# Constant products on TensorE ahead of its waits, in a message-passing kernel on one core

## The chip, the cores and the metric

The kernel runs on one core of a Trainium2 chip. A core has TensorE (matrix products, PE in the profile; its weight loads are PEld), VectorE (DVE), ScalarE (ACT), GpSimd (POOL), the queue engine SyncE (SP) and 16 DMA engines. The metric is the device time of one execution in microseconds (us); less is better.

## The reference

A graph has 100000 nodes with 48 features each and 25000 edges, sorted by their target row. Four layers follow one another; each adds its result to x and normalizes each row (mean and variance over the 48 features).

```python
edge_index = jnp.stack([src, dst])
x = _layernorm(x + _L0_gnn_ref(x, edge_index, edge_weight))   # 10 times: h = 0.9 * segment_sum(norm * h[col], row) + 0.1 * x
x = _layernorm(x + _L1_gnn_ref(x, src, dst, edge_weight, W1, b1))   # segment_sum(w * x[col]) @ W1 + b1
x = _layernorm(x + _L2_gnn_ref(x, edge_index, W2, b2))   # relu(segment_sum(norm * x[col]) @ W2.T + b2)
x = _layernorm(x + _L3_gnn_ref(...))   # gated messages, segment_sum, division, own layernorm with gamma and beta
```

What matters here is the segment sum over the sorted edges, which is done again and again: ten times in the first layer, once in each of the other three. Only rows with an edge need the long way; the dense rest needs the four normalizations alone.

## The kernel before

**Tiling.** The edges are padded to 196 tiles of 128. 14 tiles make a chunk (u is 0 or 1 for the two chunks of a body), two chunks make a body, and 7 bodies hold all edges. An early part (up to about 1116 us) counts, ranks and sorts the edges, gathers node rows and builds `same`, a table of 128 x 128 matrices, one for each tile, that says which edges share a target row.

**The part that the change touches** starts at about 1116 us. It runs 41 bodies: 7 of the kind FIRST (the first pass, `peeled`), then 9 passes over two bodies each (8 STEP and one LAST; the run-time number of bodies, `nb`, is 2 in this data), with a side body before, between and behind them (5 SIDE1, then 5 SIDE3), and at the end LAYER1, LAYER2 and LAYER3 with two bodies each. The kinds LAYER1, LAYER2 and SIDE1 multiply by a weight matrix and are called THROUGH.

**One chunk on TensorE** (`pe_body`, lines from 1929) has five pieces:
- `tail(u)` (L1943 for THROUGH, L1945 otherwise) waits for the message of the chunk (`s_msg`, VectorE L1467) and sums each tile's last segment: 14 products in float32. The profile shows a float32 product as two records, so 28.
- `rows(u, 0)` (L1953 for THROUGH, L1955 otherwise) waits for a copy that ScalarE makes (`s_aggt`, L1072 or L1074) and for VectorE to be done with the banks of the last body (`s_out`). It is the first half of the tiles, 14 records.
- `carried(u)` (L1961) waits for `s_state` from VectorE (`carry`, L1489 to L1494) and makes a small product that VectorE turns into `cm` (`spread`, L1505, waits for it).
- `rows(u, 1)` is the second half of the tiles; for THROUGH it also waits for `cm` (`s_cm`).
- `complete(u)` (L1968) waits for `s_cm` and `s_conts`, adds what is carried over from earlier tiles and signals `s_agg`. VectorE goes on in `finish` (L1538 for FIRST, L1555 for STEP and LAST, L1552 and L1565 for SIDE1 and LAYER1, L1568 for LAYER2, L1572 for SIDE3 and LAYER3).

The order on TensorE is `tail(0)`, `rows(0,0)`, `carried(0)`, `rows(0,1)`, `complete(0)`, `tail(1)`, `rows(1,0)`, `carried(1)`, `rows(1,1)`, `complete(1)`, then the next body. Every engine's order is written out by hand, and each engine runs its list in order.

**What lies beside it.** In FIRST, VectorE mixes each chunk with the normalizations of edge rows (`edge_layers`), and it makes the messages of the next body ahead. In the first two bodies of a pass and in the side bodies VectorE mixes the chunks with two units of the dense rest (`dve_pair`: L1609 to L1733). GpSimd gathers the rows of the messages (L677), 28 gathers a body, and in the layers it also scatters results to `out` (L681). SyncE loads and stores the rest in order. The three layers run a plain order (`plain_body`): message, carry, spread, finish, for one chunk after the other.

**Banks.** TensorE writes eight banks: `tail` writes bank 0 (banks 0 to 3 for THROUGH), `carried` writes bank 1 (or a corner of bank 5 + 2u), `rows` and `complete` write banks 4 + 2u and 5 + 2u.

Of the kernel before, what the change touches and what calls it, by code (L numbers as in the profile page):

```python
# [15 lines left out]
P = 128  # L16
# [32 lines left out]
F32, F16, I32 = mybir.dt.float32, mybir.dt.float16, mybir.dt.int32  # L49
# [3 lines left out]
K_ID, K_PART, K_NEXT, K_NEXTT, K_BEFORE, K_DELTA, K_ROW, K_ONE = 0, 128, 135, 263, 391, 519, 519 + CH, 647 + CH  # L53
# [57 lines left out]
def build(nc, node_table, x_dense, edge_table, index_cols, src_cols, edge_rows, cf_in, ch_in, w1, b1, w2t, b2,  # L111
          g1t, gb1, g2t, gb2, embt, adaptt, gamma, beta, out):
    with ExitStack() as ctx:
        def sb(name, shape, dt=F32):
            return ctx.enter_context(nc.sbuf_tensor(name, shape, dt))
# [4 lines left out]
        def sems(name):  # L120

            return [sem(f"{name}{u}") for u in range(2)]
# [22 lines left out]
        cf = sb("cf", [P, K_W])  # L145
# [123 lines left out]
        def bank(b, n=512, parts=P, at=0):  # L269
            return ps[0:parts, b * 512 + at:b * 512 + at + n]  # L270
# [30 lines left out]
        s_aggt, s_conts = sems("s_aggt"), sems("s_conts")  # L301
# [63 lines left out]
        def counted(what, kind, s, nb, j):  # L365

            w = PER_BODY[what].get(kind, 0)
            return j * w + before(what, kind, s, nb) if w else before(what, kind, s, nb)
# [9 lines left out]
        def carried_at(kind, u):  # L378

            return bank(5 + 2 * u, F, CH, STT_AT) if kind in THROUGH else bank(1, XW if kind == FIRST else F, CH, u * XW)  # L380
# [14 lines left out]
        def settled(eng):  # L395


            eng.sem_inc(s_settled, 1)
# [49 lines left out]
        def load_first(eng):  # L448

            return eng.value_load(nb_i[0:1, 1:2], min_val=0, max_val=BODIES - 2)  # L450
# [458 lines left out]
        def _(act):  # L909
# [116 lines left out]
            def square(n):  # L1026

                cen, sq, _, _, buf, _ = ln_chunk
                act.wait_ge(cen, n + 1)
                nc.scalar.activation(buf[:, 1], buf[:, 0], ACT.Square).then_inc(sq, 1)  # L1030

            def root(n, eps=0):
                _, _, var, sd, _, st = ln_chunk
                act.wait_ge(var, n + 1)
                nc.scalar.activation(st[:, 2], st[:, 1], ACT.Sqrt, bias=eps_c[:, eps:eps + 1], scale=1.0 / F).then_inc(sd, 1)
# [116 lines left out]
        def _(dve):  # L1152
# [262 lines left out]
            def center(chain, ln, n, x):  # L1415

                cen, _, _, _, buf, st = ln
                chain.link(v.tensor_reduce(st[:, 0], x, AX_X, ALU.add))
                v.scalar_tensor_tensor(buf[:, 0], st[:, 0].unsqueeze(2).broadcast_to([P, CH, F]), -1.0 / F, x, ALU.mult, ALU.add).then_inc(cen, 1)  # L1419
# [341 lines left out]
        def _(pe):  # L1761
            mm = nc.tensor.matmul
# [163 lines left out]

            a0 = load_first(pe)

            def pe_body(kind, s, j, b, first=False):
                m = counted("body", kind, s, nb, j)  # L1930
                width = XW if kind == FIRST else F

                through = w_sb[:, 1 if kind == LAYER2 else 0, :] if kind in THROUGH else ident[0:width, 0:width]

                def tail(u):

                    pe.wait_ge(s_msg[u], m + 1)
                    settled(pe)
                    for k in range(CH):
                        msg = msg_f[:, u, k * width:(k + 1) * width]  # L1940
                        at = b * (2 * CH * P) + (u * CH + k) * P
                        if kind in THROUGH:
                            ins = mm(ps[0:width, k * P:(k + 1) * P], msg, same[:, bass.ds(at, P)], start=True, stop=True)  # L1943
                        else:
                            ins = mm(bank(0, 1, width, u * CH + k), msg, same[:, bass.ds(at + (P - 1), 1)], start=True, stop=True)  # L1945
                    ins.then_inc(s_tail[u], 1)

                def rows(u, half):

                    for k in range(half * GR, (half + 1) * GR):  # L1950
                        dst = bank(4 + 2 * u + half, width, P, (k % GR) * width)
                        if kind in THROUGH:
                            mm(dst, aggt[:, k * P:(k + 1) * P], through, start=(k % GR == 0), stop=False)  # L1953
                        else:
                            mm(dst, same_s[:, k * P:(k + 1) * P], msg_f[:, u, k * width:(k + 1) * width], start=(k % GR == 0), stop=False)  # L1955

                def carried(u):

                    pe.wait_ge(s_state[u], m + 1)
                    settled(pe)  # L1960
                    mm(carried_at(kind, u), state[0:width, u, 0:CH], through, start=True, stop=True).then_inc(s_stt[u], 1)  # L1961

                def complete(u):
                    pe.wait_ge(s_cm[u], m + 1)
                    pe.wait_ge(s_conts[u], m + 1)
                    settled(pe)
                    for half in range(2):
                        ins = mm(bank(4 + 2 * u + half, GR * width), cont_s[:, u, :],  # L1968
                                 cm[:, u, half * GR * width:(half + 1) * GR * width], start=False, stop=True)
                    ins.then_inc(s_agg[u], 1)  # L1970

                tail(0)
                for u in range(2):
                    pe.wait_ge(s_aggt[u], m + 1)
                    if not first:
                        pe.wait_ge(s_out[u], m)
                    settled(pe)
                    rows(u, 0)
                    carried(u)
                    if kind in THROUGH:  # L1980
                        pe.wait_ge(s_cm[u], m + 1)
                        settled(pe)
                    rows(u, 1)
                    complete(u)
                    if u == 0:
                        tail(1)

            peeled(pe, None, lambda i, first: pe_body(FIRST, 0, i, i, first))
            pe_body(side_kind(0), 0, 0, 0)
            for s in range(STEPS + 1):  # L1990
                kind, t = step_kind(s), s + 1
                with pe.Fori(0, nb) as j:
                    pe_body(kind, s, j, place(a0, j, 0))
                pe_body(side_kind(t), t, 0, t % SIDE)
# [53 lines left out]
```

## Time and profile before

| | us |
|---|---|
| three runs: median (lowest to highest) | 3374.88 (3374.53 to 3379.52) |
| the profiled execution's own time | 3377.1 |
| its span, first to last instruction | 3375.5 |
| of the span, before the touched part | about 1116 |

| engine | busy us | share of the span |
|---|---|---|
| TensorE products (PE) | 1880.4 | 56% |
| VectorE | 2379.4 | 70% |
| ScalarE | 940.6 | 28% |
| GpSimd | 1752.2 | 52% |

The profile is of one execution. "Busy" of TensorE is the union of its records, whose ends are modelled. The mean granted clock of TensorE over the span is 0.641 of full speed; it has two levels, 1.00 (2.4 GHz) and 0.50 (1.2 GHz). In the views, "A <-B" behind an idle time means that A's engine stood idle until B released it.

### The profile page before, as it was taken

Reading aid. Unit: us, or ns where it says so; the run is one execution under the profiler, and the core shown is the slowest. Engines: PE = TensorE matmul, PEld = TensorE weight load, DVE = VectorE, ACT = ScalarE, POOL = GpSimd, SP = SyncE. Lnnn points to the kernel's source line nnn. Section 1 sums busy time; section 2 is a strip of 40 time slices with the busy share of each in tenths; the row PEclk is TensorE's granted clock in tenths of the full one; section 3 lists DMA queues with packets and bytes.
Section 4 is the critical chain, followed back from the end, with each engine's and each line's share of the span. In section 5 each row is a group of like instructions: output and inputs, shape, how many; then the busy total and the mean of one; then the engine's idle time right before and its main releaser. Section 6 shows DMA issues by size and latency. Waiting matters only on the chain.

```text
span 3375.5 us, 45018 instructions
## 1 busy us (share of the span) xinstructions
PE 1880.4 (56%) x13086; PEld 1507.2 (45%) x13086; DVE 2379.4 (70%) x4849; ACT 940.6 (28%) x1914; POOL 1752.2 (52%) x1788
## 2 busy tenths in 40 slices
PE   7997677884888544535554555444344443514211
PEld 6776455554777444434443444333234343413211
DVE  7887888882555777788988989888798887212213
ACT  7775222220111222222322323222222222101000
POOL 7774366766677600043634335353443333777774
PEclk9998788886999555555555555555555555555555
DMA  2342344435332444333223233332323223212100
GB/s 61 76 99 66 95 109 107 105 97 178 81 82 71 104 141 131 115 130 106 76 89 109 85 105 93 100 94 70 100 80 98 74 68 92 73 46 67 31 24 10
DMA packets 258229, 298.67 MB, mean 88 GB/s; under 512 B 152882, under 2 KB 192164, under 8 KB 257958
## 3 DMA queue, kind: packets, MB, share of 16 engines
q1 hardware_dynamic: 164502, 187.61, 19.0%
q0 software_dynamic: 52416, 51.15, 7.8%
q10 hardware_dynamic: 41168, 58.36, 5.2%
q8 instruction: 46, 0.75, 0.1%
q14 instruction: 97, 0.79, 0.1%
HBM read 174.60 MB, written 126.49 MB: 89 GB/s over the span
## 4 chain that ended last, share of the span: by engine, by line
DVE 34%; PE 21%; issue 20%; POOL 13%; DMA 5%; ACT 4%; SPq 1%; DVEq 1%; POOLq 0%; ACTq 0%
POOL shared L677 8%; POOL out L681 5%; PE ps L1774 5%; DVE uns L1616 3%; PE ps L1783 3%; DVE same L1314 3%; PE ps L1790 3%; DVE late L1717 2%; DVE same L1192 2%; PE ps L1880 1%; DVE lns L1424 1%; PE ps L1914 1%; DMA shared<-d_zero 1%; DVE same L1198 1%; PE ps L1910 1%
## 5 line engine op out<-in xcount | busy, mean ns | idle before, releaser
L677 POOL DMA_INDIRECT shared<-d_table,pidx x560 | 624.3, 1115 | 320.6 <-issue 167.3
L1955 PE MATMUL ps<-shared,same_s 128*128 128x48 f32 (+1 forms) x1792 | 411.3, 416 | 264.1 <-ACT same_s L1074 264.1
L1955 PEld LDWEIGHTS ps<-shared,same_s 128*128 128x128 f32 x1792 | 391.6, 330 | 275.9 <-issue 268.3
L677 POOL DMA_INDIRECT shared<-in_node_table,idx x392 | 409.8, 1045 | 132.1 <-issue 118.5
L825 POOL COPY pidx<-ptr 128x14 int32 x48 | 16.4, 341 | 760.8 <-DVE shared L1467 397.8
L1945 PE MATMUL ps<-same,shared 128*48 (+3 forms) x1792 | 156.0, 220 | 448.8 <-DVE shared L1467 448.8
L1945 PEld LDWEIGHTS ps<-same,shared 128*48 128x48 f32 (+1 forms) x1792 | 150.9, 196 | 509.6 <-issue 509.6
L1783 PE MATMUL ps<-same 128*128 128x512 f16 (+1 forms) x1176 | 286.5, 408 | 75.4 <-DVE same L1304 44.7
L1040 ACT ACTIVATE late<-late 128x672 f32<-128x672 f32 x266 | 201.4, 761 | 450.2 <-DVE late L1611 225.0
L1774 PE MATMUL ps<-same 128*128 128x128 f16 x4116 | 247.3, 221 | 15.6 <-issue 9.1
L681 POOL DMA_INDIRECT d_sorted<-shared,idx x196 | 217.1, 1107 | 66.0 <-issue 51.7
L1774 PEld LDWEIGHTS ps<-same 128*128 128x128 f16 x4116 | 237.2, 99 | 30.8 <-issue 27.1
L1968 PE MATMUL ps<-cm,cont_s 14*128 14x336 f32 (+1 forms) x328 | 214.7, 806 | 50.5 <-DVE cm L1505 50.5
L1192 DVE TENSOR_SCALAR same<-cj,early 128x896 f16<-128x896 f16 x588 | 222.4, 449 | 16.7 <-PE ps L1774 16.7
L1616 DVE TENSOR_REDUCE uns<-late 128x14 f32<-128x672 f32 x266 | 215.0, 842 | 24.9 <-ACT late L1040 23.2
L1783 PEld LDWEIGHTS ps<-same 128*128 128x128 f16 x1176 | 126.1, 111 | 220.0 <-issue 121.4
L1030 ACT ACTIVATE late<-late 128x672 f32<-128x672 f32 x74 | 56.4, 762 | 518.7 <-DVE late L1419 497.1
L1943 PE MATMUL ps<-same,shared 128*48 128x128 f32 (+1 forms) x504 | 94.8, 375 | 176.0 <-DVE shared L1467 176.0
L921 ACT ACTIVATE same<-cj,early 128x128 f16<-128x128 f16 x588 | 180.5, 388 | 32.7 <-PE ps L1838 23.9
L1943 PEld LDWEIGHTS ps<-same,shared 128*48 128x48 f32 x504 | 86.7, 180 | 196.7 <-issue 193.3
L1046 ACT ACTIVATE uns<-uns,eps_c 128x14 f32<-128x14 f32 x266 | 81.5, 306 | 276.1 <-DVE uns L1616 274.5
L677 POOL DMA_INDIRECT shared<-d_y,pidx x112 | 125.8, 1123 | 58.5 <-issue 33.4
(246 smaller groups left out, 3920.5 us busy)
## 6 DMA issues: line engine op xcount, KB each, us to landing
same<-d_hilo SPq DMA_DIRECT2D x112, 224.0 KB, 3.7
d_table<-late SPq DMA_DIRECT2D x60, 343.0 KB, 2.4
late<-in_x_dense ACTq DMA_DIRECT2D x28, 672.0 KB, 5.0
out<-late ACTq DMA_DIRECT2D x28, 672.0 KB
shared<-d_y SPq DMA_DIRECT2D x46, 336.0 KB
d_z<-late SPq DMA_DIRECT2D x46, 336.0 KB, 3.4
d_pref<-late SPq DMA_DIRECT2D x42, 343.0 KB
same<-d_src SPq DMA_DIRECT2D x28, 448.0 KB, 4.6
```

Of the source, the lines that this page charges most:

```text
L677: pool.indirect_dma_start(dst, None, table, bass.IndirectOffsetOnAxis(ap=index, axis=0), bounds_check=rows - 1, oob_is_err=False).then_inc ...
L681: pool.indirect_dma_start(table, bass.IndirectOffsetOnAxis(ap=index, axis=0), src, None, bounds_check=rows - 1, oob_is_err=False).then_inc ...
L921: ins = nc.scalar.activation(far16[h][:, k * P:(k + 1) * P], iota, ACT.Abs, bias=lo_n[:, at])
L1040: nc.scalar.activation(usq[:, w], ut[:, w], ACT.Square).then_inc(s_usq, 1)
L1192: ins = v.tensor_scalar(ohh[h][:, k * BINS:(k + 1) * BINS], iota, hi_c[:, bass.ds(first_tile + k, 1)], None, ALU.is_equal)
L1616: v.tensor_reduce(uns[:, 1, w], usq[:, w], AX_X, ALU.add).then_inc(s_uvar, 1)
L1774: ins = mm(ps[:, b * P:(b + 1) * P], ohh[h][:, k * BINS + b * P:k * BINS + (b + 1) * P], ohl[h][:, k * P:(k + 1) * P], start=False, stop=( ...
L1783: ins = mm(ps[:, (2 + 2 * h) * 512 + at:(2 + 2 * h) * 512 + at + w], tab[:, b * P:(b + 1) * P], oht[h][:, b * GC + at:b * GC + at + w], st ...
L1943: ins = mm(ps[0:width, k * P:(k + 1) * P], msg, same[:, bass.ds(at, P)], start=True, stop=True)
L1945: ins = mm(bank(0, 1, width, u * CH + k), msg, same[:, bass.ds(at + (P - 1), 1)], start=True, stop=True)
L1955: mm(dst, same_s[:, k * P:(k + 1) * P], msg_f[:, u, k * width:(k + 1) * width], start=(k % GR == 0), stop=False)
L1968: ins = mm(bank(4 + 2 * u + half, GR * width), cont_s[:, u, :], cm[:, u, half * GR * width:(half + 1) * GR * width], start=False, stop=True)
```

## The change

TensorE gets a helper `idle_work(n, at)`. It makes n products of a constant 128 x 128 matrix with a constant 128 x 256 one, both float16 views of the constants in `cf`, and writes them into the first 256 columns of bank `at`. Nobody reads the result; each bank is written anew afterwards. Four places call it:
- at the head of a body (not in the very first one): 8 products into bank 0;
- ahead of `rows(u, 0)` (not in the very first body): the wait for `s_out` now comes first, then 4 products into bank 4 + 2u, then the wait for `s_aggt`;
- in `carried(u)`, ahead of the wait for `s_state`: 4 products into bank 1;
- in `complete(u)`, ahead of the wait for `s_cm`: 4 products into bank 0.

```diff
+            still_w, still_x = cf[:, K_ROW:K_ROW + P // 2].bitcast(F16), cf[:, K_BEFORE:K_BEFORE + P].bitcast(F16)
+
+            def idle_work(n, at):
+
+                for k in range(n):
+                    mm(bank(at, 2 * P), still_w, still_x, start=True, stop=True)
+
             def pe_body(kind, s, j, b, first=False):
...
                 def carried(u):
 
+                    idle_work(4, 1)
                     pe.wait_ge(s_state[u], m + 1)
...
                 def complete(u):
+                    idle_work(4, 0)
                     pe.wait_ge(s_cm[u], m + 1)
                     pe.wait_ge(s_conts[u], m + 1)
...
+                if not first:
+                    idle_work(8, 0)
                 tail(0)
                 for u in range(2):
-                    pe.wait_ge(s_aggt[u], m + 1)
                     if not first:
                         pe.wait_ge(s_out[u], m)
+                        settled(pe)
+                        idle_work(4, 4 + 2 * u)
+                    pe.wait_ge(s_aggt[u], m + 1)
                     settled(pe)
                     rows(u, 0)
                     carried(u)
```

## Rows read from the trace of the kernel before

**Rows 1.** The page: engines' busy time, and TensorE's granted clock in 40 slices.
```profile
PE 1880.4 (56%) x13086; PEld 1507.2 (45%) x13086; DVE 2379.4 (70%) x4849; ACT 940.6 (28%) x1914; POOL 1752.2 (52%) x1788
...
PEclk9998788886999555555555555555555555555555
```

**Rows 2.** Windows: stretch, length, busy us (count) of PE, PEld, DVE, ACT, POOL, clock, DMA.
```profile
1116.00:1460.00 344.00, 172.01 (x908) 144.56 (x908) 254.33 (x490) 92.80 (x160) 45.97 (x46) 0.51 0.48 137
1460.00:2860.00 1400.00, 661.08 (x3436) 555.68 (x3434) 1207.03 (x1938) 396.67 (x697) 608.45 (x567) 0.52 0.29 88
2860.00:3376.00 516.00, 155.05 (x744) 129.93 (x744) 120.88 (x175) 39.04 (x56) 354.31 (x350) 0.53 0.18 46
```

**Rows 3.** Waits of 1116 to 1460 us: who waited for whom: total us, times, longest.
```profile
DVE cm L1505 <- PE ps L1961: 14.0, 7, 2.3
```

**Rows 4.** Who waited for L1968 in 1460 to 2860 us: total us, times.
```profile
  DVE late L1552: 3.7, 5
```

**Rows 5.** Timeline, FIRST, chunk 0: start, us, engine, line, tiles, count, [idle before].
```profile
1213.93 3.20 PE L1955 MATMUL ps<-shared,same_s 128*128 128x51 f32 x14 [17.82 <-ACT same_s L1074]
1217.06 0.35 PE L1961 MATMUL ps<-cf,state 51*14 51x51 f32 x2
...
1217.45 0.89 DVE L1505 TENSOR_TENSOR cm<-ps,cf 14x714 f32<-14x714 f32 x1 [2.19 <-PE ps L1961]
...
1220.50 2.74 PE L1968 MATMUL ps<-cm,cont_s 14*128 14x357 f32 x4
```

**Rows 6.** Timeline, FIRST, chunk 1 of the same body.
```profile
1234.90 0.33 PE L1961 MATMUL ps<-cf,state 51*14 51x51 f32 x2 [0.33 <-DVE state L1494]
...
1236.32 0.88 DVE L1505 TENSOR_TENSOR cm<-ps,cf 14x714 f32<-14x714 f32 x1
```

**Rows 7.** Float16 products of the early part: timeline, its window, and the chain's piece.
```profile
114.50 5.41 PE L1783 MATMUL ps<-same 128*128 128x512 f16 x14 [1.93 <-DVE same L1198]
...
114.50:119.90 5.40, 5.40 (x14) 1.89 (x14) 2.48 (x7) 0.00 (x0) 4.32 (x5) 0.50 0.40 123
...
131.53 2.67 PE ps L1783 x14
```

**Rows 8.** Timeline, SIDE1, chunk 0 (one of five such bodies).
```profile
1748.47 0.34 PE L1961 MATMUL ps<-w_sb,state 48*14 48x48 f32 x2
...
1748.84 0.84 DVE L1505 TENSOR_TENSOR cm<-ps,cf 14x672 f32<-14x672 f32 x1
...
1752.95 2.60 PE L1968 MATMUL ps<-cm,cont_s 14*128 14x336 f32 x4
...
1755.90 0.27 DVE L1552 COPY late<-dis 128x14 f32<-128x14 f32 x1 [0.73 <-PE ps L1968]
```

**Rows 9.** Timeline, two STEP bodies: completes of both chunks, finish(0), next tail(0).
```profile
1950.02 2.60 PE L1968 MATMUL ps<-cm,cont_s 14*128 14x336 f32 x4
...
1954.09 0.85 DVE L1555 TENSOR_TENSOR late<-ps,coef 128x672 f32<-128x672 f32 x1
...
1968.58 2.57 PE L1968 MATMUL ps<-cm,cont_s 14*128 14x336 f32 x4 [2.13 <-DVE cm L1505]
1974.78 0.39 PE L1945 MATMUL ps<-same,shared 128*48 x3 [3.62 <-DVE shared L1467]
```

**Rows 10.** Waits of GpSimd between 2876 and 3304 us: its longest one.
```profile
POOL shared L677 <- DMA shared<-d_pref: 15.1, 1, 15.1
```

**Rows 11.** Timeline, the last chunk of LAYER3.
```profile
3320.98 2.40 PE L1945 MATMUL ps<-same,shared 128*48 x28 [82.70 <-DVE shared L1467]
...
3332.74 0.86 DVE L1572 TENSOR_TENSOR late<-ps,rtot 128x672 f32<-128x672 f32 x1 [5.06 <-PE ps L1968]
```

**Rows 12.** Windows, as in rows 2: tail of SIDE1, behind it, one body of FIRST.
```profile
1737.90:1741.50 3.60, 3.60 (x17) 3.44 (x18) 3.57 (x5) 1.29 (x2) 0.59 (x1) 0.50 1.00 320
1741.60:1744.90 3.30, 1.30 (x12) 1.04 (x10) 3.23 (x7) 2.08 (x4) 1.14 (x1) 1.00 0.94 314
...
1213.90:1225.70 11.80, 11.77 (x62) 9.91 (x62) 7.63 (x11) 2.42 (x6) 0.00 (x0) 0.50 0.52 157
```

## The prediction

> **What bounds the kernel now.** I read the page first. TensorE is busy 1880.4 us, but its granted clock is about 0.9 in the first third and 0.5 from there on [rows 1]. The change touches only the part from 1116 us. The windows cut that part in three [rows 2]: the first pass (344 us, VectorE 254.3 busy, TensorE 172.0), the passes with their side bodies (1400 us, VectorE 1207.0, TensorE 661.1) and the layers (516 us, GpSimd 354.3, TensorE 155.1). The clock is 0.51 to 0.53 in all three. So TensorE has room everywhere and is slow everywhere; VectorE sets the pace first, GpSimd later. What a faster or slower TensorE is worth is then a matter of places: where does another engine stand still because of it? Three views answer that. The waits of the first pass show VectorE's `cm` waiting for `carried` 7 times, 14.0 us in all, once in each of the 7 bodies [rows 3]. In the passes VectorE waits for `complete` only in the 5 SIDE1 bodies, 3.7 us in all [rows 4]. In the layers GpSimd hides TensorE (below), except at the last chunk.
>
> **The price of one group.** The trace has no such product, but its float16 products with 128 weights stand near it. At clock 0.50, 14 of them took 5.41 us [rows 7]; they are 7 of 512 and 7 of 384 columns, 6272 columns, so 0.86 ns a column. At full clock 14 took 2.67 us, or 0.43 ns. A constant product of 256 columns is then 0.22 us, a group of four 0.88 us (0.44 at full clock), the eight 1.77 us. The weight load, 1.89 us busy within those 5.40 [rows 7], hides behind the products. From above: if the four didn't overlap and each paid the start and drain of a lone record, I would allow twice that, 1.7 us. From below: nothing makes a product free while TensorE works in order, so 0.44 us is the floor. I take 0.88 us, since the clock before each priced place is 0.50. Per body there are 32 of them, 16 in the very first: 41 x 32 - 16 = 1296 products, 286 us of TensorE in gaps or on the path.
>
> **Part 1, `carried` in FIRST.** In chunk 0 TensorE gets ScalarE's copy, runs the first rows for 3.20 us and `carried` behind them without a break, and VectorE stands still 2.19 us until `cm` can start 0.04 us behind its end [rows 5]. The state was there long before, so the four products fall between the rows and `carried`: + 0.88 us on VectorE's path in each of 7 bodies, **6.2 us**. In chunk 1, `carried` ends at 1235.23 and `cm` starts at 1236.32 [rows 6], a slack of 1.09, above 0.88: nothing. `complete` and the tails are far from their readers here: chunk 0 is complete at 1223.24 [rows 5], and VectorE is busy with edge rows for some 6 us more. If that cover were gone it would be another 0.88 for each chunk.
>
> **Part 2, SIDE1.** In chunk 0 of a SIDE1 body VectorE waits 0.73 us for `complete` [rows 8]. The second rows start only with `cm`, `complete` follows them without a break, so the four products in front of it add their whole 0.88: 5 x 0.88 = **4.4 us**. `carried` ends at 1748.81 and `cm` starts at 1748.84 [rows 8], so the group ahead of `carried` adds up to 0.85 as well. It adds less where the clock is up: the clock rises behind the tail of a SIDE1 body (0.50, then 1.00) [rows 12], and the group ahead of `rows`, which runs while ScalarE copies, may hold it up so that the first rows run at twice the speed. Bounds 0 and 0.85 for each of 5; I take the middle, **2.1 us**. Chunk 1 has over 4 us of slack.
>
> **Part 3, STEP, LAST and SIDE3 bodies.** In chunk 0 `complete` ends at 1952.62 and its reader starts at 1954.09 [rows 9]: 1.47 of slack, 0.59 left; where VectorE did wait, it started about 0.35 behind the end [rows 8], so this still fits. In chunk 1 `complete` waits 2.13 us for `cm` [rows 9], and two groups (ahead of `carried` and of `complete`, 1.77 together) fit into that. The eight at the head run in the 3.62 us before the next tail [rows 9]. So **0 us**, with little to spare in chunk 0: 18 pass bodies and 5 SIDE3 bodies pay as soon as a group costs more than about 1.1 us.
>
> **Part 4, the layers.** In LAYER1 and LAYER2 each chunk pays 1.8 us more in its own chain. But from 2876 to 3304 us GpSimd waits for nothing longer than one load at the start [rows 10], and that load is released by a message, not by TensorE. These delays are hidden. The last chunk isn't: its chain is tail, rows, `carried`, rows, `complete`, finish, last scatter. The copy is ready early there, so three groups (ahead of rows, of `carried`, of `complete`) lengthen the stretch from 3320.98 to 3332.74 [rows 11]: **2.6 us**.
>
> **Moved waits.** `s_out` is waited for ahead of `s_aggt` instead of behind it. Both were true before the rows start, so the order costs nothing. Behind them on TensorE stands the whole rest of the chunk, but nothing gets later than the group itself.
>
> **Sum.** 6.2 + 4.4 + 2.1 + 2.6 = 15.3 us on the profiled execution's 3377.1 us: 3392.4. That execution was 2.2 us above the median of 3374.9, so I say **3390 us**.
>
> **Does the clock rise?** That is what could pay for all this. One body of FIRST kept TensorE busy 11.77 of 11.80 us and the clock stayed at 0.50 [rows 12]. The stretch of L1943 kept it busy as well, and behind it the clock was 1.00 [rows 12]. So busy time alone doesn't raise the clock; rows, `carried`, `complete` and the short tails leave it down. The groups are 0.88 us at a time between such pieces. Only at the end of a body do `complete` (2.6) and the eight (1.8) stand together, and what follows is either a wait or a tail that nobody waits for.
>
> By the Trainium skill ("TensorE: Matmul & The Clock Gate", section "Why this matters for your kernels") one keeps TensorE busy without long gaps and warms it up with matmuls to have the full clock. By that rule this change would gain, as in rival A. The trace agrees only for the stretch of L1943, and disagrees for the body of FIRST that was fully busy at 0.50.
>
> **Rivals.**
> - A, faster: the constant products lift the clock to 1.00 at the places that count. Then rows (3.20) and `complete` (2.6) halve, a group costs 0.44. FIRST gains 1.6 - 0.44 = 1.2 in each of 7 (of 2.19 at most), 8 us; SIDE1 gains what VectorE waits, 5 x 0.73 = 3.7 us; the last chunk's 11.8 us lose about half of it and pay 1.3, 4.4 us. Together -16 us: 3359 us. It decides from where the clock in front of chunk 0's rows is up in more than half of the bodies. For it: TensorE's busy share grows by 286 us. Against it: 17.82 us of idle time stand before those rows [rows 5], with one short group in them, and the fully busy stretch at 0.50. 4%.
> - B, no change: part of the price is taken up. If each group costs 0.44 and the doubtful 2.1 us are nothing, the sum is half, 15 x 0.44 = 6.6 us or less (7 + 5 + 3 groups): 3381 us. For it: nothing but the possibility that the clock is up just then. 11%.
> - C, dearer groups: the change between float16 and float32 products, or the drain, makes a group 1.3 us, the middle of 0.88 and 1.7. FIRST 9.1, SIDE1 6.5 and about 5, the last chunk 3.9, and the 23 chunks of part 3 about 0.1 each: 27 us, 3402 us. 12%.
> - D, the products don't run as written (dropped or merged): 3375 us. 1%.
>
> **How the numbers follow.** The forecast has 72%. Its own range is 3384 (`carried` of SIDE1 free and a group at 0.75) to 3397 (all of SIDE1 at 0.85, a group at 1.0). To leave no more than 2 in 10 out, the range takes in most of B and half of C: 3379 to 3401. A measurement of this kernel tells about 0.2% (6.7 us) from no change. Faster by more: A, 4%, and a little for what I don't see: 5%. Within 0.2%: B, D and the low end: 13%. Slower: 82%.
>
> **What would show it.** In the profile after: the clock still about 0.5 from 1116 us on; `cm` in FIRST waiting some 3.1 instead of 2.19 us, 7 times; the wait before L1552 about 1.6 instead of 0.73; the waits before L1555 still none; the last chunk's wait for `complete` about 0.9 longer. VectorE waiting at L1555 would show rival C. A `cm` wait in FIRST below 2.19 with a clock of 1.00 before it would show rival A and make the prediction wrong.

## The result and the profile after

The changed kernel takes 3393.41 us, median of 5 runs (3392.03 to 3395.87). The kernel before, run beside it, takes 3374.88 (3371.83 to 3379.52). The ratio is 1.0054, with a 95% interval of 1.0039 to 1.0069: slower, by 18.5 us between the medians. The profiled execution took 3392.03 us (span 3390.5), 14.9 us more than the profiled one of before. The readings below compare these two profiles.

The page after, engines' busy time and the granted clock in 40 slices, then the three windows (both as in rows 1 and 2, the stretches moved with the work), then the group of instructions that the change added (count, busy us, mean ns):

```profile
PE 2154.4 (64%) x14382; PEld 1649.7 (49%) x14382; DVE 2380.5 (70%) x4849; ACT 940.6 (28%) x1914; POOL 1747.3 (52%) x1788
...
PEclk9998788886999555555555555555555555555555
```
```profile
1116.00:1468.00 352.00, 222.00 (x1136) 169.79 (x1136) 255.62 (x493) 94.04 (x161) 47.67 (x46) 0.51 0.47 134
1468.00:2875.00 1407.00, 847.37 (x4318) 652.30 (x4319) 1206.21 (x1935) 395.43 (x696) 604.78 (x567) 0.52 0.29 88
2875.00:3391.00 516.00, 193.38 (x928) 150.39 (x926) 120.62 (x175) 39.04 (x56) 351.73 (x349) 0.53 0.18 46
```
```profile
L1934 PE MATMUL ps<-cf 128*128 128x256 f16 x1296 | 319.9, 406 | 27.7 <-DVE shared L1432 27.7
```

The 1296 products ran (406 ns is the mean of single records, which overlap), TensorE is busy 274 us more, and the clock is what it was: 0.51, 0.52, 0.53 against the same three numbers in [rows 2]. VectorE and GpSimd do the same work as before. So the change paid for its products and got no clock for them. The rest is a matter of places. Line numbers of the steps have moved by 7 or 8: `carried` is now L1969 (L1961 before), `complete` L1977 (L1968), rows L1962 and L1960, tails L1952 and L1950.

The first pass. The waits of 1116 to 1480 us, which answer to [rows 3], and the timeline of a FIRST body's chunk 0, which answers to [rows 5]:

```profile
DVE cm L1505 <- PE ps L1969: 20.2, 7, 3.2
```
```profile
1215.42 3.20 PE L1962 MATMUL ps<-shared,same_s 128*128 128x51 f32 x14 [8.01 <-ACT same_s L1074]
1218.41 1.06 PE L1934 MATMUL ps<-cf 128*128 128x256 f16 x4
1219.40 0.35 PE L1969 MATMUL ps<-cf,state 51*14 51x51 f32 x2
...
1219.78 0.89 DVE L1505 TENSOR_TENSOR cm<-ps,cf 14x714 f32<-14x714 f32 x1 [3.04 <-PE ps L1969]
```

The rows still take 3.20 us, the group stands between them and `carried`, and VectorE's standstill is 3.04 us where it was 2.19. Over the seven waits it is 20.2 against 14.0: + 6.2 us. Six of the seven grew by 0.84 or 0.85, the very first body's by 1.07 (0.92 to 1.99); that one lies between 0.92 and 1.32 in the other kernels without a group there, so some 0.2 of the 6.2 may be scatter.

SIDE1, chunk 0, which answers to [rows 8]:

```profile
1752.30 1.73 PE L1960 MATMUL ps<-w_sb,same_s 48*128 48x48 f32 x14 [1.88 <-ACT same_s L1072]
1753.96 0.61 PE L1934 MATMUL ps<-cf 128*128 128x256 f16 x4
1754.50 0.25 PE L1969 MATMUL ps<-w_sb,state 48*14 48x48 f32 x2
...
1755.79 0.83 DVE L1505 TENSOR_TENSOR cm<-ps,cf 14x672 f32<-14x672 f32 x1
...
1759.89 1.04 PE L1934 MATMUL ps<-cf 128*128 128x256 f16 x4
...
1763.81 0.18 DVE L1552 COPY late<-dis 128x14 f32<-128x14 f32 x1 [1.76 <-PE ps L1977]
```

`complete` is waited for 1.76 us where it was 0.73; over the five bodies the waits before L1552 grew from 3.7 us [rows 4] to 8.6, + 4.9. `cm`, by contrast, doesn't wait here: the first rows took 1.73 us, at full clock, so `carried` ended (1754.75) 1.04 us ahead of its reader. That is so in four of the five SIDE1 bodies; in the kernel before, the same rows took 1.73, 3.19, 3.19, 2.60 and 2.73 us in the five.

A STEP body, chunk 0, then chunk 1, which answers to [rows 9]:

```profile
1961.82 2.60 PE L1977 MATMUL ps<-cm,cont_s 14*128 14x336 f32 x4
...
1965.04 0.85 DVE L1555 TENSOR_TENSOR late<-ps,coef 128x672 f32<-128x672 f32 x1
...
1979.53 2.58 PE L1977 MATMUL ps<-cm,cont_s 14*128 14x336 f32 x4 [0.47 <-DVE cm L1505]
```

In chunk 0 the slack behind `complete` is 0.62 us (1964.42 to 1965.04), where it was 1.47. In chunk 1 TensorE's own wait for `cm` went from 2.13 to 0.47 us. Both groups were swallowed by waits that were there.

The last chunk, which answers to [rows 11]:

```profile
3333.55 2.40 PE L1952 MATMUL ps<-same,shared 128*48 x28 [75.06 <-DVE shared L1467]
...
3347.69 0.86 DVE L1572 TENSOR_TENSOR late<-ps,rtot 128x672 f32<-128x672 f32 x1 [5.92 <-PE ps L1977]
```

From the tail to the finish it is 14.14 us where it was 11.76: + 2.4 us. In the three layers `cm` waits 40.8 us in all (27.9 before, 12 times in both), and GpSimd hid what lies ahead of the last chunk: up to the last chunk it waits for nothing longer than one load, 15.0 us (15.1 before).

6.2 + 4.9 + 2.4 is 13.5 of the 14.9 us. One wait of `cm` in SIDE1 (0.42) is a further part; the rest is of the size by which loads and gathers differ from one execution to the next (single bodies moved by up to 2 us either way).

### The profile page after: what moved, and what is told of

Its sections match the earlier page's. It is cut to its first block, busy times and chain, and to the rows that moved or that the text cites. A ratio compares the mean times of both kernels' runs of the same rounds, so it can differ in the third digit from the quotient of the medians.

```text
span 3390.5 us, 47720 instructions
## 1 busy us (share of the span) xinstructions
PE 2154.4 (64%) x14382; PEld 1649.7 (49%) x14382; DVE 2380.5 (70%) x4849; ACT 940.6 (28%) x1914; POOL 1747.3 (52%) x1788
## 4 chain that ended last, share of the span: by engine, by line
DVE 32%; PE 23%; issue 20%; POOL 13%; DMA 5%; ACT 4%; DVEq 1%; SPq 1%; POOLq 0%; ACTq 0%
POOL shared L677 7%; POOL out L681 5%; PE ps L1774 5%; DVE same L1314 3%; PE ps L1783 3%; PE ps L1790 3%; DVE uns L1616 2%; PE ps L1962 2%; DVE same L1192 2%; PE ps L1977 2%; PE ps L1880 1%; DVE late L1717 1%; DVE lns L1424 1%; PE ps L1914 1%; DVE same L1198 1%
## 5 line engine op out<-in xcount | busy, mean ns | idle before, releaser
L1962 PE MATMUL ps<-shared,same_s 128*128 128x48 f32 (+1 forms) x1792 | 407.2, 413 | 157.1 <-ACT same_s L1074 157.1
L1962 PEld LDWEIGHTS ps<-shared,same_s 128*128 128x128 f32 x1792 | 393.2, 331 | 183.9 <-issue 175.1
L1952 PE MATMUL ps<-same,shared 128*48 (+3 forms) x1792 | 156.2, 220 | 379.9 <-DVE shared L1467 379.9
L1952 PEld LDWEIGHTS ps<-same,shared 128*48 128x48 f32 (+1 forms) x1792 | 151.0, 196 | 424.7 <-issue 424.6
L1934 PE MATMUL ps<-cf 128*128 128x256 f16 x1296 | 319.9, 406 | 27.7 <-DVE shared L1432 27.7
L1192 DVE TENSOR_SCALAR same<-cj,early 128x896 f16<-128x896 f16 x588 | 222.9, 450 | 15.4 <-PE ps L1774 15.3
L1934 PEld LDWEIGHTS ps<-cf 128*128 128x128 f16 x1296 | 173.0, 150 | 115.7 <-issue 68.7
L1977 PE MATMUL ps<-cm,cont_s 14*128 14x336 f32 (+1 forms) x328 | 214.8, 806 | 12.8 <-DVE cm L1505 12.8
L1950 PE MATMUL ps<-same,shared 128*48 128x128 f32 (+1 forms) x504 | 99.6, 389 | 153.3 <-DVE shared L1467 153.3
L1950 PEld LDWEIGHTS ps<-same,shared 128*48 128x48 f32 x504 | 91.0, 187 | 169.9 <-issue 165.9
```

The lines of the kernel that those rows point to most:

```text
L1192: ins = v.tensor_scalar(ohh[h][:, k * BINS:(k + 1) * BINS], iota, hi_c[:, bass.ds(first_tile + k, 1)], None, ALU.is_equal)
L1934: mm(bank(at, 2 * P), still_w, still_x, start=True, stop=True)
```

## The experiments

Two questions. Which groups cost what, and does the sum of parts give the whole? And: is the clock out of reach for idle products, or were these only in the wrong place and too few? The theory was that of the prediction: a short group is a plain delay of 0.88 us wherever an engine waits for what stands behind it. The rival was A, that constant products can raise the clock.

**One place at a time.** Of the change only the group ahead of `carried`, only that ahead of `complete`, or only the eight at the head and the four ahead of the rows are kept.

```
 carried:    idle_work(4, 1)            # e1_carried keeps this alone
 complete:   idle_work(4, 0)            # e2_complete keeps this alone
 head, rows: idle_work(8, 0); idle_work(4, 4 + 2 * u)   # e3_head_rows keeps these
```

> Only the groups of four ahead of carried are left. Theory (a group costs 0.88 us where it stands on the path, at clock 0.50): the first pass pays 7 x 0.88 = 6.2 us, so VectorE's wait for carried before cm is 20.2 us in 7 times, as with the whole change; the last chunk pays 0.9. In SIDE1 nothing stands ahead of the rows now, so the clock should have fallen there before them as in the kernel before, and carried costs up to 0.85 in each of 5, 2.8 us by the slacks of the kernel before. Together 8 to 10 us over the kernel before. Rival C (the switch between float16 and float32 makes a group dearer): 11 us or more and a wait above 21 us. Rival A (the clock pays for it): the wait at 14 us or less and a time within 2 us of the kernel before.

> Only the groups of four ahead of complete are left. Theory: the 5 SIDE1 bodies pay 0.88 each (VectorE's wait before L1552 there goes from 0.6 to 0.8 to about 1.6 us each) and the last chunk 0.9: 5.3 us. The wait for carried before cm in the first pass is back at 14.0 us in 7 times. No STEP chunk waits, its slack of 1.47 us holds. Rival C: 8 us or more, and waits at L1555. Rival A: within 1 us of the kernel before.

> Only the eight at the head of a body and the four ahead of rows are left, 16 of the 32 products a body. Theory: all of them stand in idle time but the four ahead of the last chunk's rows: 0.9 us, so within 2 us of the kernel before; the waits for carried and complete in the first pass and SIDE1 are those of the kernel before. The clock stays up longer in front of the first rows of SIDE1. Rival (these groups cost too, by filling TensorE's queue ahead of its waits): 4 us or more. Rival A: faster than the kernel before by over 3 us.

The medians, all against 3377.11 us of before: `carried` alone 3386.17, ratio 1.0026 (1.0017 to 1.0035), + 9.1 us; `complete` alone 3380.08, 1.0009 (1.0000 to 1.0018), + 3.0; head and rows 3378.98, 1.0004 (0.9996 to 1.0013), + 1.9. The sum is 14.0 us, beside 18.5 between the medians and 14.9 between the profiles of the whole change; each of the three intervals is about 3 us to either side, so the parts don't contradict the whole and don't prove it to the us. With `carried` alone FIRST's seven `cm` waits are 20.1 us, as expected (rival C wanted more than 21). Who waited for `complete` in SIDE1, with `carried` alone and then with `complete` alone:

```profile
  DVE late L1552: 3.8, 5
```
```profile
  DVE late L1552: 8.6, 5
```

So the 4.9 us of SIDE1 belong to the group ahead of `complete`, though its kernel's median shows 3.0, short of the 5.3 expected (which is inside the interval of 0 to 6.1). The group ahead of `carried` is the dearest, as expected. The kernel with head and rows alone has FIRST as before (the `cm` waits sum to 14.4 us) and SIDE1 too (3.7 us); what it costs can't be told from nothing.

The first of these kernels also corrects a reading. In SIDE1, chunk 0, without any group ahead of the rows:

```profile
1761.91 1.73 PE L1960 MATMUL ps<-w_sb,same_s 48*128 48x48 f32 x14 [2.53 <-ACT same_s L1072]
1763.57 0.61 PE L1934 MATMUL ps<-cf 128*128 128x256 f16 x4
1764.12 0.25 PE L1969 MATMUL ps<-w_sb,state 48*14 48x48 f32 x2
```
```profile
1761.30:1764.60 3.30, 2.46 (x20) 2.05 (x20) 3.23 (x6) 2.00 (x3) 1.14 (x1) 1.00 0.25 97
```

The clock is 1.00 at these rows all the same. So what keeps it up there isn't the group ahead of the rows; behind the same tail it stays up for a shorter or a longer time, in one kernel in some bodies and in another in others. In this kernel these rows took 3.19, 1.73, 1.73, 1.73 and 2.94 us in the five bodies, and where they took 3.19 and 2.94 `cm` waited, 0.89 and 0.63 us.

**All groups doubled.** The numbers of the change, 4, 4, 8 and 4, become 8, 8, 16 and 8.

> Every group doubled: 8 where there were 4, 16 where there were 8. Theory: the first pass pays 7 x 1.77 and about 0.3 in chunk 1, 14.5 us, so the wait before cm is about 26.5 us for chunk 0; SIDE1 pays 5 x 1.77 at complete and 1 to 4 at carried; the last chunk 5.3. Now the slack of the pass bodies is used up: VectorE waits at L1555 and L1572, about 0.6 in chunk 0 (14 of 23 are not followed by the wait for gathers that takes it up) and up to 0.9 in chunk 1 of the second STEP bodies: 9 and 7 us. Together 40 to 50 us over the kernel before, well over twice the change's 15 to 18. Rival A (more constant work lifts the clock): the clock of the passes clearly above 0.55 and less than 25 us over. A rival in which the price is simply in proportion: 30 to 37 us.

3426.94 us, ratio 1.0145 (1.0124 to 1.0167), + 49.8 us: more than twice the cost of the single groups. Who waited for `complete` from 1490 to 2910 us, and a STEP body's chunk 0:

```profile
  DVE late L1555: 15.9, 34
  DVE late L1552: 12.9, 5
  DVE late L1572: 2.8, 5
```
```profile
2006.03 1.91 PE L1934 MATMUL ps<-cf 128*128 128x256 f16 x8
2007.86 2.60 PE L1977 MATMUL ps<-cm,cont_s 14*128 14x336 f32 x4
...
2010.65 0.86 DVE L1555 TENSOR_TENSOR late<-ps,coef 128x672 f32<-128x672 f32 x1 [0.46 <-PE ps L1977]
```

The slack of 0.62 us is gone, and the wait of L1555 for `complete`, which neither before nor after has, is there 34 times. That is the point named in the prediction, a group dearer than about 1.1 us; a double group is 1.8. FIRST's `cm` waits, L1552's and the last chunk's grew further too. And the windows' clocks are 0.53, 0.55 and 0.55 (0.51, 0.52 and 0.53 in the change): twice the products raised it only a little. The rival in proportion (30 to 37 us) and A (less than 25 us) are both out.

**A long group where there is room.** FIRST's chunk 0 has a long gap: in the profile of before TensorE is idle 17.82 us ahead of the rows [rows 5], and, as the group's start below shows, for the last 9 of these the banks are free. All the groups of the change are left out, and one long one stands there, or a short one.

```
 pe.wait_ge(s_out[u], m)
 settled(pe)
-idle_work(4, 4 + 2 * u)
+if kind == FIRST and u == 0:
+    idle_work(48, 4)               # e5_first_long; 12 in e8_first_short
 pe.wait_ge(s_aggt[u], m + 1)
```

> None of the change's groups. In their place one long group of 48 constant products, in the first chunk of each FIRST body but the first one, behind the wait for the chunk's freed banks and ahead of the wait for aggt. In the trace of before that gap starts some 9 us ahead of the rows (rows at 1213.93 us). Theory (a cold product takes 0.22 us, 0.11 us at full clock, and only a group that fills a good part of such a gap lifts the clock): the granted clock is at 1.00 when the rows start, the first half of the rows takes about 1.6 us where it took 3.2, and the wait of cm for the carried product falls from 2.19 to about 0.6 us; 6 or 7 bodies by 1.6 us is 10 to 11 us saved, about 3366 us beside 3377 of before. Rival (the clock stays at 0.50 whatever the idle products do): 48 by 0.22 is 10.6 us, longer than the gap, so the rows start some 1.5 us late in each body and the time rises by about 10 us.

> The kernel of e5 with 12 products in the place of 48, nothing else. 12 by 0.22 us is 2.6 us, over more than 5 us ahead of the rows. Theory (too little to lift the clock, and wholly inside a gap): rows at 0.50, the wait of cm for the carried product unchanged at about 2.19 us, no change of the time, 3377 us within 0.1%. Rival (what counts is that TensorE was given anything at all in the gap): the clock rises as in e5 and the time falls by the same 10 us.

With 48 products, timeline and then the clock of the group's start, of its rest, and of the second rows:

```profile
1204.70 6.92 PE L1934 MATMUL ps<-cf 128*128 128x256 f16 x48 [8.08 <-DVE shared L1432]
1213.71 2.36 PE L1962 MATMUL ps<-shared,same_s 128*128 128x51 f32 x14 [2.10 <-ACT same_s L1074]
...
1216.38 0.89 DVE L1505 TENSOR_TENSOR cm<-ps,cf 14x714 f32<-14x714 f32 x1 [1.35 <-PE ps L1968]
```
```profile
1204.70:1207.80 3.10, 3.10 (x15) 2.23 (x16) 2.46 (x8) 0.18 (x1) 0.00 (x0) 0.50 0.92 230
1207.90:1214.60 6.70, 4.60 (x42) 3.96 (x41) 5.97 (x14) 3.15 (x5) 0.00 (x0) 1.00 0.69 236
...
1214.70:1219.00 4.30, 4.30 (x22) 4.04 (x21) 2.38 (x5) 1.07 (x2) 0.00 (x0) 0.50 0.55 214
```
```profile
DVE cm L1505 <- PE ps L1968: 5.6, 7, 1.4
```

The clock rises within the group and is still up when the rows begin. This is the body that gained least; in the other five with a group the rows took 1.74 us and `cm` waited 0.51 to 0.83 us. The very first body has no group and its `cm` waited 1.00 us. The seven waits fell from 14.0 to 5.6 us, and the profiled execution (3368.75 us) is 8.4 below that of before. With 12 products the same place gives nothing:

```profile
1206.26 2.72 PE L1934 MATMUL ps<-cf 128*128 128x256 f16 x12 [7.78 <-DVE shared L1432]
1215.27 3.20 PE L1962 MATMUL ps<-shared,same_s 128*128 128x51 f32 x14 [6.30 <-ACT same_s L1074]
```

The medians, against 3377.08 of before: 3374.38 with 48, ratio 0.9989 (0.9979 to 0.9998); 3377.47 with 12, ratio 1.0010 (1.0001 to 1.0019), so with 12 there is no gain, and by the interval a small loss. Both kernels have the two waits in the new order, so that isn't what gains. So the theory of the long group holds in its mechanism; the median gained 2.7 us, not the 10 expected, and why it is less than the 8.4 us of the profile, which lies outside the interval (0.7 to 7.1 us), isn't settled (its 11 runs lie between 3367.39 and 3381.15). Only constant float16 products were tried; whether a long group of another kind would do the same isn't known.

**Two additions.** The next kernel adds six products ahead of the wait for `cm` that stands before the second rows. That wait is there for THROUGH alone, so the six run in SIDE1, LAYER1 and LAYER2 (108 products in the trace). The expectation below counts FIRST and LAYER3 in as well, but the edit puts none there. The one after it also has 100 products in the last layer.

```
 if kind in THROUGH:
+    idle_work(6, 0)                # e6_first_through, e7_layer3
     pe.wait_ge(s_cm[u], m + 1)
...
 if u == 0:
+    if kind == LAYER3:             # e7_layer3 (100); e9, e10, e11 (130)
+        pe.wait_ge(s_oidx[0], j + 1)
+        idle_work(100, 0)
     tail(1)
```

> The kernel of e5, and in FIRST, SIDE1 and the layers a group of 6 constant products in every chunk, behind the carried product and ahead of the wait for cm, which stands there before the second half of the rows. Theory: where the clock is up, the group is short (0.7 us) and fills a wait that exists anyway, so the clock stays up through the second half of the rows and the complete products, in FIRST's first chunks and in those SIDE1 chunks that follow a stretch at full clock; where the clock is at 0.50 the group takes 1.3 us, of which the wait for cm hides about 1 us. Time 0 to 4 us less than e5, about 3364. Rival (the second half of the rows has no slack left for it where the clock is down): 2 to 6 us more than e5, the wait for the complete products in SIDE1 0.3 to 0.8 us longer in each chunk.

> The kernel of e6, and in the last layer a long group of 100 constant products ahead of the second chunk's tail, behind a wait that lets it start when the index of that body is copied (in the trace of before at 3305.1 us, 15.9 us ahead of the last chunk's tail at 3320.98). In all but the last body GpSimd's scatters hide it. Theory: the last chunk's tail, rows and complete products run at full clock: the tail takes 1.2 us where it took 2.4, the rows 1.6 where they took 3.2, and the chain behind the last message gets 3 to 5 us shorter; time about 3360, 3 to 5 us less than e6. Rival (the group at 0.50 for its whole length, 100 by 0.22 is 22 us): the last tail starts 6 us late and the time is 6 us more than e6.

With the six: 3368.13 us, ratio 0.9975 (0.9965 to 0.9985), the lowest median of all. But its profile doesn't show the six doing it: FIRST, which has none of them, is as without (`cm` waits 6.1 us, 5.6 without), and the waits before L1552, where they could act, are 29.1 us in the whole kernel (27.9 without). The 6.2 us between the medians of the kernels with and without them are more than the 0 to 4 expected and aren't explained, and what six products would do in FIRST wasn't tried. With the 100: 3369.93, ratio 0.9978 (0.9967 to 0.9989), nothing more where 3 to 5 us were expected. The profile says why: the group and the last tail,

```profile
3299.19 12.86 PE L1934 MATMUL ps<-cf 128*128 128x256 f16 x100 [65.83 <-POOL oidx L877]
3316.07 2.29 PE L1952 MATMUL ps<-same,shared 128*48 x28 [4.02 <-DVE shared L1467]
```

TensorE stood idle 4.02 us between the group and the tail. The granted clock was still 1.00 in that idle stretch and 0.58 over the tail, which took 2.29 us: it fell 0.3 us behind the tail's start.

**Up to the tail.** 130 products in the last layer: with the 48 of FIRST, alone, and with 54 in FIRST.

> The kernel of e5, and in the last layer one group of 130 constant products ahead of the second chunk's tail, started by the copied index of the body. In e7 100 products took 12.86 us, and ended 4.0 us ahead of the last tail, which still took 2.29 us, so the clock had fallen again. Theory (the clock must still be up when the tail starts): 30 more at 0.11 us end 0.7 us ahead of the tail, the last tail takes 1.2 us, the rows 1.6 to 3.2, the wait ahead of L1572 in the last chunk falls from 5.06 to 2 to 4 us, and the time is 2 to 5 us below e5's 3374, near 3371. Rival (the clock goes down at the change from the group to the tail, whatever the distance): the last chunk as in e5, time as e5.

> No group but that of 130 in the last layer, as in e9, ahead of the second chunk's tail. Theory: the first pass stays as before, cm waiting 2.2 us in each of the 7 FIRST bodies; only the stretch behind the last message changes, by 2 to 5 us, so 3373 beside 3377 of before. Rival (the group overshoots the last message's arrival by up to 1 or 2 us, or the clock doesn't hold): no gain, 3377 to 3379.

> The kernel of e9 with 54 products in the place of 48 in FIRST. In the trace of e5 the group of 48 took 6.9 to 8.0 us and ended 1.0 to 2.1 us ahead of the rows; in the body in which it ended earliest the first rows took 2.36 us, in the other five 1.74. Theory: six more products at 0.11 us shorten that gap by 0.66 us in each body without delaying the rows, all six bodies have rows of 1.74 us, 0.6 us less than e9 or nothing that can be told from it. Rival (the group overshoots, since the clock rises at another moment in every body): up to 1 us later in some bodies, up to 4 us more than e9.

The group of 130 alone, the last chunk:

```profile
3302.82 16.96 PE L1934 MATMUL ps<-cf 128*128 128x256 f16 x130 [68.39 <-POOL oidx L877]
...
3319.71 1.89 PE L1952 MATMUL ps<-same,shared 128*48 x28
3321.64 1.73 PE L1962 MATMUL ps<-shared,same_s 128*128 128x48 f32 x14
...
3323.49 1.76 PE L1962 MATMUL ps<-shared,same_s 128*128 128x48 f32 x14
3325.18 2.60 PE L1975 MATMUL ps<-cm,cont_s 14*128 14x336 f32 x4
...
3328.04 0.86 DVE L1572 TENSOR_TENSOR late<-ps,rtot 128x672 f32<-128x672 f32 x1 [3.60 <-PE ps L1975]
```

From the tail to the finish it is 8.33 us where it was 11.76 [rows 11], and the group ended just as the tail could start. All rows run at full clock, `complete` again at half. The tail took 1.89 us, not the 1.2 that were expected of full clock. The median is 3373.88 against 3377.55, ratio 0.9990 (0.9981 to 0.9999), - 3.7 us, as expected. With the 48 of FIRST as well it is 3369.46, 0.9981 (0.9967 to 0.9994); there the last chunk gained less, since its second rows took 2.86 us and L1572 waited 4.70, not the 2 to 4 expected. With 54 it is 3372.65, 0.9987 (0.9977 to 0.9997), not to be told from the one with 48, and the body at 1216.45 us still had rows of 2.05 us, so not all six became 1.74. The seven `cm` waits are 5.3 us, where the four kernels with 48 have 5.3 to 6.9; the rows started late in no body, so the overshoot of the rival didn't come either.

All five kernels with the long group in FIRST are below before, by 2.7 to 9.0 us between medians, and none of the intervals reaches 1. They beat both kernels. Which of the five is best isn't settled.

## Why the prediction was right

Predicted were 3390 us, 3379 to 3401, and slower; measured were 3393.4. Step by step:

- **The price of a group**, 0.88 us from the float16 products of another part of the kernel [rows 7]: the waits of FIRST grew by 0.85 us each in the steady bodies (2.19 to 3.04). Right. The bound from above, 1.7 us, rests on no row; nothing here came near it.
- **Part 1**, 6.2 us: 6.2 measured, 5.1 of it in the six later bodies and 1.07 in the first. Chunk 1 paid nothing, as said.
- **Part 2, ahead of `complete`**, 4.4 us: 4.9 measured, 1.0 instead of 0.88 for each. The group alone at that place gave the same 4.9.
- **Part 2, ahead of `carried`**, 2.1 us: this term was mis-sized. One `cm` of the five waited, 0.42 us. The bounds were 0 and 0.85 for each, read from one body; in the trace of before the slack behind `carried` is 1.06, 0.03, 0.03, 0.33 and 0.33 us in the five, so the body shown was one of the tightest. The middle was taken where four of five cases came out at the lower end, because the first rows ran at full clock there. The reason given was half wrong: the clock is indeed up at the first rows, but the kernel with `carried`'s group alone shows that no group ahead of the rows is needed for it. Why four bodies ran so and not one, as before, stays open.
- **Part 3**, 0 us with 0.59 us of slack left: 0.62 left, no wait of L1555 for `complete`. Doubling the groups brought the wait, 34 times, as the margin of 1.1 us says.
- **Part 4**, 2.6 us in the last chunk: 2.4. The layers' delays ahead of it stayed behind GpSimd.
- **The sum**, 15.3 us on the profiled execution: 14.9 between the profiles. That it came so close is partly luck: the parts found in the waits are 6.2 + 4.9 + 2.4 + 0.4 = 13.9, 1.4 less than predicted, and 1.0 us of scatter between two executions makes up most of that. Between the medians it is 18.5, with an interval of 1.0039 to 1.0069, that is 13 to 23 us. The prediction took 2.2 us off, because the profiled execution of before stood that much above the median of three runs. The medians of before in the three later series (26 to 30 runs each) are 3377.1, 3377.1 and 3377.6, so the profiled 3377.1 was an ordinary execution and the 2.2 us should have stayed: 3392.4 would have been 1 us short. That 1 us is the 1.4 by which the profiled execution of after lies below its median, less the 0.4 by which the sum was too high.
- **The range.** Its two inner ends don't come out of the terms named: `carried` of SIDE1 free and a group at 0.75 give about 3386, not 3384, and all of SIDE1 at 0.85 with a group at 1.0 gives about 3394, not 3397. The stated range of 3379 to 3401 is wider than either, and the measurement lies well inside it.
- **The clock**: 0.51, 0.52, 0.53 as before. Rival A didn't come about in this change. But half of the argument against it was wrong: from the body of FIRST that stayed at 0.50 while busy [rows 12] nothing follows for constant products. The long group shows that they do raise the clock if enough of them stand together, and that the gap of FIRST was long enough for that. The chance of 4% was for this change's groups, and for those it held.
- **Rivals B, C and D**: each group that an engine waited behind cost its whole price, and none cost the 1.3 us of C; L1555 didn't wait for `complete`; the 1296 products are in the trace.

By the Trainium skill ("TensorE: Matmul & The Clock Gate", section "Why this matters for your kernels") TensorE is to be warmed up by matmuls and kept from long gaps. The runs agree for the long groups: 48 and 130 products lifted the clock for the work behind them, and with 4.02 us of idle time between 100 products and the tail the clock over the tail was 0.58. They don't agree for the body of FIRST that stayed at 0.50 while TensorE was busy for 11.77 of 11.80 us.

## What to carry to other kernels

Work put ahead of a wait is free only where that wait is long enough: read the slack of each place (end of the producer to start of the reader), compare it with the group's price, and look at the place again when the group is doubled. To buy clock with idle products, first find a gap that holds a group long enough to end at full clock (here 48 products in 9 us did, 12 didn't), let the group end just ahead of the work that somebody waits for, and leave all other places alone; between work and a reader that has no slack even four products are a pure loss. The gain can't be more than what the waiting engine stood still for, and here it was small: 2.7 to 9.0 us of 3377, which took 8 to 12 runs of each kernel to see.

## What the runs showed of the hardware

- The granted clock rose from 0.50 to 1.00 within a group of constant 256-column float16 products, 3.1 us into it in one body of FIRST (1204.70 to 1207.80) and 5.3 us into it in the next (1250.28 to 1255.60). It didn't rise in a body of FIRST that was busy for 11.77 us with float32 rows, `carried`, `complete` and a tail [rows 12].
- At full clock 14 records of float32 rows took 1.74 us in FIRST, against 3.20 at half; in the last chunk 1.73 against 3.22.
- Once up, the clock didn't last through the chunk: in the body of FIRST shown it was back at 0.50 from 1214.70 on, in the middle of the first rows, and in the last chunk behind 130 products at `complete` (0.50 from 3325.20 on), although TensorE was busy without a break from the rows on in both. With the 48 of FIRST as well, the second rows of that last chunk already took 2.86 us.
- At which point of the body the clock fell differed from body to body of one kernel, so that the same rows took 1.74 or 2.36 us behind 48 products.
